# Second expert layer: weighting and residual inside the expert loop, slots summed by TensorE, final norm on VectorE alone

## The chip, the cores and the metric

One core of one Trainium2 chip runs the whole program. The metric is the device time of one execution in microseconds (us), the median of several runs. The profiled execution is a further one; its span runs from its first to its last instruction.

## The reference, cut to what matters

The model has four layers on x (8 x 256 tokens of 256 numbers): attention, a mixture of 4 experts (one per token), sparse attention, and a mixture of 8 experts (two per token). The change concerns mostly the last one:

```python
x = x + _L1_ffn_ref(_layernorm(x), ...)

logits = jnp.einsum('bsd,de->bse', x, Wg) + bg
topk_vals, topk_idx = jax.lax.top_k(logits, 2)
topk_w = jax.nn.softmax(topk_vals, axis=-1)
h = jax.nn.relu(jnp.einsum('bsd,edf->bsef', x, W1) + b1)
eo = jnp.einsum('bsef,efd->bsed', h, W2) + b2
sel = jnp.take_along_axis(eo, topk_idx[..., None], axis=2)
mixed = jnp.sum(sel * topk_w[..., None], axis=2)
y = mixed + x
mu = jnp.mean(y); var = jnp.mean(jnp.square(y - mu))
return gamma * (y - mu) * jax.lax.rsqrt(var + LN_EPS) + beta
```

The x inside is the normed one; the old x is added once more behind the norm. Top 2 of 8 gives weights that sum to 1.

## The kernel before, in words

The program runs five phases, each with a barrier at its end: setup, attention 0, expert layer 0, attention 1, expert layer 1. Every engine has its own instruction stream, written by hand, and engines wait for each other by semaphores. Both expert layers are built by `mixture` (L1020); what is said here is for layer 1 where the two differ.

**Routing.** VectorE norms the 16 tiles of 128 tokens (L1277, L1278), SP writes the normed rows to memory in four DMAs (L1133), TensorE computes the gate, and VectorE turns the choices into slots: each expert's tokens are packed into tiles of 128 slots, 39 tiles in layer 1 and 19 in layer 0. Three small tables come out: `source`, the token of each slot (L1373), `target`, the row of the result (L1372), and the expert of each tile (L1364). The weights of the two choices come out at L1315. In layer 1 VectorE then adds beta to the whole of x (L1392).

**Expert loop.** `tiles` (L1099) is the order for all engines. For a tile GpSimd gathers 128 normed rows from memory into one of two buffers (L1165) by an indirect DMA, four tiles ahead. TensorE turns them (L1498), two tiles ahead, and multiplies by W1 one tile ahead (L1509) and by W2 (L1538). ScalarE copies the turned rows (L1217) and the expert's W1 (L1224) and applies the activation (L1234). VectorE adds b1 (L1380) and, on the way out of PSUM, b2 (L1387). GpSimd scatters the result to its row by another indirect DMA (L1178). Each engine reads the expert's number from a table into a register ahead of its instruction.

In each iteration TensorE does: transposes of tile j+2, W1 of tile j+1, then W2 of tile j after `hT` of j and the result of j-1 (there is one PSUM buffer for results). VectorE does: b1 of tile j+1, then the result of tile j.

**Tail, layer 1.** When all scatters have landed, SP loads the results back, eight DMAs of 512 KB (L1140), four tiles of one slot each. VectorE mixes them into the normed rows with the weights (L1418), takes statistics (L1405, L1427, L1430) and an inverse root with one Newton step (`inverse_root`, L91, with ScalarE's square root at L1249). ScalarE also weighs two tiles of each later group (L1243) for GpSimd to add (L1186). ScalarE normalizes a group (L1256), GpSimd multiplies by gamma and adds x (L1192, L1195); the last group is finished by VectorE (L1443, L1447). SP writes the output (L1146, L1150). In layer 0 the tail is an addition (L1455) and statistics.

Of the kernel before, what the change touches and what calls it, by code (L numbers as in the profile page):

```python
# [26 lines left out]
P = 128  # L27
# [992 lines left out]
def mixture(nc, c, ins, layer):  # L1020
# [12 lines left out]
    LAST = NT // GROUP - 1  # L1033

    xn_dram = nc.dram_tensor(f"normed{layer}", [TOKENS, D], F32, kind="Internal").ap()
    ys_dram = nc.dram_tensor(f"results{layer}", [K * TOKENS + TILES * P, D], F32, kind="Internal").ap()
    with ExitStack() as st:
# [35 lines left out]
        xs = [sb(f"xs{p}", [P, D]) for p in range(2)]  # L1074
# [3 lines left out]
        y = [sb(f"y{p}", [P, D]) for p in range(2)]  # L1078

# [3 lines left out]
        if layer:  # L1083
            wts, gam, bet = sb("wts", [P, 2, NT]), sb("gam", [P, D]), sb("bet", [P, D])
            rstd2, shift = sb("rstd2", [P, NT]), sb("shift", [P, NT])
            names += " dif edif x_beta eps2 root2 rstd2 var2 shift z_step z_gamma z out weighed first z_last z_half"
        s = sems(nc, f"f{layer}", names)
        s["xs_in"], s["y_out"] = ([nc.alloc_semaphore(f"f{layer}_{n}{p}") for p in range(2)] for n in ("xs_in", "y_out"))
        s["back"] = [nc.alloc_semaphore(f"f{layer}_back{n}") for n in range(NT // GROUP)]
# [9 lines left out]
        def tiles(eng):  # L1099

            last = (TILES - 4) // 2 * 2
            yield 0, 0, 4
            yield 1, 1, 4
            with eng.Fori(1, last // 2) as n:
                yield 2 * n, 0, 4
                yield 2 * n + 1, 1, 4
            for j in range(last, TILES):
                yield j, j % 2, TILES - 1 - j

        def token_tiles(eng):  # L1110
# [7 lines left out]
            yield NT - 1, 1, False  # L1118

        @block.sync
        def _(sp):
# [8 lines left out]
            for n in range(NT // GROUP):  # L1131
                sp.wait_ge(s["xcopy"], (n + 1) * GROUP)
                sp.dma_start(xn_dram[n * GROUP * P:(n + 1) * GROUP * P, :].rearrange("(t p) d -> p t d", p=P),  # L1133
                             xn[:, n * GROUP:(n + 1) * GROUP, :]).then_inc(s["xn_out"], 16)
            for p in range(2):
                sp.wait_ge(s["y_out"][p], 16 * ((TILES + 1 - p) // 2))
            for n in range(NT // GROUP):
                for k in range(K):
                    first = k * TOKENS + n * GROUP * P
                    sp.dma_start(back[:, k, n * GROUP:(n + 1) * GROUP, :],  # L1140
                                 ys_dram[first:first + GROUP * P, :].rearrange("(t p) d -> p t d", p=P)).then_inc(s["back"][n], 16)
            if layer:
                tokens_out = c.out.rearrange("b (t p) d -> p (b t) d", p=P)
                for n in range(LAST):
                    sp.wait_ge(s["z"], n + 1)
                    sp.dma_start(tokens_out[:, n * GROUP:(n + 1) * GROUP, :], c.x[:, n * GROUP:(n + 1) * GROUP, :]).then_inc(s["out"], 16)  # L1146
                for n in range(2):
                    half = slice(LAST * GROUP + 2 * n, LAST * GROUP + 2 * (n + 1))
                    sp.wait_ge(s["z_half"], n + 1)
                    sp.dma_start(tokens_out[:, half, :], c.x[:, half, :]).then_inc(s["out"], 16)  # L1150
                sp.wait_ge(s["out"], 16 * (LAST + 2))

        @block.gpsimd
        def _(pool):
# [6 lines left out]
            def gather(j, p):  # L1162
                if j >= 2:
                    pool.wait_ge(s["xsT_ps"], j - 1)
                nc.gpsimd.indirect_dma_start(out=xs[p][:, :], out_offset=None, in_=xn_dram[:, :],  # L1165
                                             in_offset=bass.IndirectOffsetOnAxis(ap=source[:, j:j + 1], axis=0)
                                             ).then_inc(s["xs_in"][p], 16)

            pool.wait_ge(s["xn_out"], 16 * (NT // GROUP))
            pool.wait_ge(s["routed"], 2)  # L1170
            for j in range(4):
                gather(j, j % 2)
# [435 lines left out]
```

## Time and profile before

| | |
|---|---|
| time, median of 3 runs | 1087.38 us (1086.91 to 1087.67) |
| span of the profiled execution | 1086.2 us |
| its own time, with what lies around the span | not recorded; the median is 1.18 us above the span |
| mean granted TensorE clock | 0.859 |
| busy in the whole span | TensorE 805.1 us (74%), VectorE 658.5 (61%), ScalarE 454.5 (42%), GpSimd 439.4 (40%) |
| second expert layer | routing from 830.8, expert loop from 884.4 to 1034.7, tail to the end |

### The profile page before, as it was taken

The page shows a single profiled execution, that of the slowest core. Times are in us where ns is not written, and L with a number is a line of the kernel's source. Part 1 is how long each engine was busy: PE and PEld are TensorE (multiplying, and loading weights), DVE is VectorE, ACT ScalarE, POOL GpSimd, SP SyncE. Part 2 cuts the span into 40 slices and gives each one's busy share as a digit, 9 for nine tenths or more (in the row PEclk, how much of TensorE's full clock was granted, in tenths as well). Part 3 has the DMA queues.
Part 4 walks back from the last instruction along what each step waited for, and adds up shares of the span by engine and source line. Part 5 has one row for each costly group of instructions (what it writes and reads, how often), then busy time and mean ns, then how long its engine had stood idle before and what let it go on. Part 6 is the DMA issues. An engine that isn't in the chain of part 4 may idle for free. (4 is left out here: it accounts for less than half of the span.)

```text
span 1086.2 us, 19597 instructions
## 1 busy us (share of the span) xinstructions
PE 805.1 (74%) x6105; PEld 607.3 (56%) x6107; DVE 658.5 (61%) x1702; ACT 454.5 (42%) x744; POOL 439.4 (40%) x416
## 2 busy tenths in 40 slices
PE   2667877878785589999266789889885449999900
PEld 1424544555443589999243556656554449999800
DVE  4477788888957612222425798979976752323358
ACT  4414434444341254444041666656562125555421
POOL 1005566656892022221040354545453035555434
PEclk9868899999996589999775998989996569999955
DMA  6054445344411111110236544544312102222251
GB/s 184 22 146 130 100 87 138 99 117 105 119 41 40 58 40 34 39 38 26 87 85 129 138 127 118 140 117 135 100 45 69 58 29 69 72 68 72 59 182 60
DMA packets 126242, 95.73 MB, mean 88 GB/s; under 512 B 14325, under 2 KB 119061, under 8 KB 125974
## 3 DMA queue, kind: packets, MB, share of 16 engines
q1 hardware_dynamic: 104454, 60.30, 21.9%
q10 hardware_dynamic: 16160, 19.47, 5.5%
q0 software_dynamic: 5568, 15.21, 4.6%
q8 instruction: 31, 0.51, 0.2%
q14 instruction: 29, 0.24, 0.1%
HBM read 67.62 MB, written 27.14 MB: 87 GB/s over the span
## 5 line engine op out<-in xcount | busy, mean ns | idle before, releaser
L629 ACT ACTIVATE a_pt<-ps 128x512 f32<-128x512 f32 x256 | 144.9, 598 | 216.3 <-PE ps L921 200.2
L463 POOL TENSOR_TENSOR a_pt<-a_pt,a_counts 128x512 int32<-128x512 int32 x128 | 166.8, 1326 | 124.7 <-ACT a_pt L629 124.2
L1509 PE MATMUL ps<-f_xsT,f_w 128*128 128x128 f32 x1232 | 150.4, 279 | 0.0
L901 PE MATMUL ps<-a_ks,a_qs 96*128 96x256 bf16 x512 | 99.9, 306 | 63.3 <-DVE a_m L714 42.5
L1509 PEld LDWEIGHTS ps<-f_xsT,f_w 128*128 128x128 f32 x1232 | 145.8, 196 | 0.1
L1538 PE MATMUL ps<-w,f_hT 128*128 x616 | 142.8, 380 | 1.6 <-DVE f_y L1387 1.6
L1380 DVE TENSOR_TENSOR f_hT<-ps,f_b 128x512 f32<-128x512 f32 (+1 forms) x58 | 50.2, 866 | 136.5 <-PE ps L1509 136.5
L1178 POOL DMA_INDIRECT results<-f_y,f_target x58 | 57.4, 989 | 161.3 <-DVE f_y L1387 161.3
L1538 PEld LDWEIGHTS ps<-w,f_hT 128*128 128x128 f32 x616 | 112.6, 190 | 15.3 <-issue 2.4
L921 PE MATMUL ps<-a_qs,a_ks 99*128 99x256 bf16 (+1 forms) x512 | 97.3, 285 | 27.9 <-DMA a_qs<-maxima 17.0
L751 DVE RECIPROCAL a_sums<-a_sums 128x128 f32<-128x128 f32 x128 | 112.8, 918 | 6.6 <-ACT a_out L583 6.6
L722 DVE TENSOR_REDUCE a_m<-ps 128x8 f32<-128x512 f32 x128 | 81.3, 677 | 55.9 <-PE ps L901 54.7
L714 DVE CUSTOM_DVE_ANT_0 ps<-ps,a_floor 128x256 f32<-128x256 f32 x256 | 100.3, 452 | 16.7 <-issue 16.6
L901 PEld LDWEIGHTS ps<-a_ks,a_qs 96*128 96x128 bf16 x512 | 42.5, 104 | 117.7 <-DVE a_m L714 64.1
L1165 POOL DMA_INDIRECT f_xs<-normed,f_source x58 | 60.0, 1035 | 107.0 <-DVE f_source L1373 81.0
L1224 ACT COPY f_w<-w 128x1024 f32 (+1 forms) x58 | 76.6, 1325 | 28.4 <-issue 18.4
L921 PEld LDWEIGHTS ps<-a_qs,a_ks 99*128 99x128 bf16 (+1 forms) x512 | 46.0, 101 | 64.7 <-ACT a_pt L629 21.9
L1234 ACT ACTIVATE f_hT<-f_hT 128x512 f32<-128x512 f32 (+1 forms) x58 | 44.6, 770 | 86.1 <-DVE f_hT L1380 86.1
L1387 DVE TENSOR_TENSOR f_y<-ps,f_b 128x256 f32<-128x256 f32 x58 | 24.6, 425 | 88.1 <-PE ps L1538 88.1
L948 PE MATMUL ps<-a_pt,a_vz 128*32 128x256 f32 x1024 | 70.2, 393 | 4.7 <-POOL a_pt L463 3.4
L948 PE MATMUL ps<-a_pt,den_ones 128*32 128x256 f32 x1024 | 70.3, 393 | 0.0
L471 POOL TENSOR_TENSOR a_sums<-a_sums,a_times 128x256 f32<-128x256 f32 x32 | 23.3, 728 | 106.1 <-DVE a_sums L751 105.9
(221 smaller groups left out, 1246.4 us busy)
## 6 DMA issues: line engine op xcount, KB each, us to landing
w<-in_L_ffn_W ACTq DMA_DIRECT2D x32, 512.0 KB, 3.9
parts<-a_parts SPq DMA_DIRECT2D x32, 384.0 KB, 3.0
a_qs<-parts SPq DMA_DIRECT2D x192, 64.0 KB, 2.9
a_ks<-parts SPq DMA_DIRECT2D x192, 64.0 KB, 2.8
w<-results SPq DMA_DIRECT2D x12, 512.0 KB, 6.3
a_ctx<-in_ctx SPq DMA_DIRECT2D x16, 256.0 KB, 3.2
normed<-f_xn SPq DMA_DIRECT2D x8, 512.0 KB, 2.9
x<-in_x ACTq DMA_DIRECT2D x1, 2048.0 KB, 17.6
```

Of the source, the lines that this page charges most:

```text
L463: nc.gpsimd.tensor_tensor(bits, bits, counts[p][:, :], ALU.mult).then_inc(s["p"], 1)
L629: nc.scalar.activation(pt[:, n % PB, :], ps_st[:, n % 2, :], ACT.Exp).then_inc(s["p" if sparse else "exp"], 1)
L714: op = nc.vector.tensor_tensor_reduce(out=scores, in0=scores, scale=1.0, scalar=-2 * NEG, op0=ALU.add, op1=ALU.max, in1=floor[:, t, :], ac ...
L722: nc.vector.tensor_reduce(dst, src, AX.X, ALU.max).then_inc(s["max"], 1)
L751: nc.vector.reciprocal(quarter, quarter).then_inc(s["rec"], 1)
L901: op = nc.tensor.matmul(ps_s[:, n % 2, t * S:(t + 1) * S], qs[p][0:SROWS, head(n), t * P:(t + 1) * P], ks[p][0:SROWS, head(n), :], start=T ...
L921: op = nc.tensor.matmul(ps_st[:, n % 2, t * S:(t + 1) * S], ks[p][0:KROWS, head(n), t * P:(t + 1) * P], qs[p][0:KROWS, head(n), :], start= ...
L948: op = nc.tensor.matmul(out, lhs, rhs, start=start, stop=stop, tile_position=(0, 32 * g), skip_group_check=not sparse)
L1165: nc.gpsimd.indirect_dma_start(out=xs[p][:, :], out_offset=None, in_=xn_dram[:, :], in_offset=bass.IndirectOffsetOnAxis(ap=source[:, j:j + ...
L1224: nc.scalar.copy(w1[p][:, :], c.w1[:, bass.ds(e * (KT * F), KT * F)]).then_inc(s["w1"], 1)
L1509: op = nc.tensor.matmul(ps_h[p][:, f * P:(f + 1) * P], w1[p][:, k * F + f * P:k * F + (f + 1) * P], xsT[p][:, k, :], start=k == 0, stop=k ...
L1538: op = nc.tensor.matmul(ps_y, hT[p][:, f, :], c.w2[:, bass.ds(e * (FT * D) + f * D, D)], start=f == 0, stop=f == FT - 1)
```

## The change

- The rows of normed tokens in memory get two more columns in layer 1, the token's two weights; SP writes them with one more DMA behind the normed rows, and GpSimd waits for it before its first gather. The gather thus brings a slot's row and its weights.
- VectorE computes before the loop which choice each slot is (`chosen`). In the loop, per tile, `own` adds b2 to the gathered row, takes the slot's weight (two operations on one column), and scales the sum; `result` then is PSUM times the weight plus that, in one operation. What is scattered is w * (W2 h + b2 + row).
- Gather buffers go from two to four, in both layers, and `tiles` unrolls by four. A gather waits for the tile four back to be turned, and in layer 1 for its `own`.
- Beta is added to x in eight pieces of two tiles, after the results of tiles 3 and 32 to 38.
- In the tail the two slots of two tiles (a unit, one PSUM bank) are summed by two matmuls with the identity. SP loads one slot and ScalarE's queue the other, in eight DMAs of 256 KB each. VectorE takes statistics from PSUM, centres and multiplies by gamma from PSUM in between the steps of the inverse root, and applies the root and adds x. ScalarE computes only the roots; GpSimd does nothing in the tail. The output goes out in eight pieces of two tiles.

```diff
-    xn_dram = nc.dram_tensor(f"normed{layer}", [TOKENS, D], F32, kind="Internal").ap()
+    UNIT = 2
+    W = D + (2 if layer else 0)
+    xn_dram = nc.dram_tensor(f"normed{layer}", [TOKENS, W], F32, kind="Internal").ap()
...
-        xs = [sb(f"xs{p}", [P, D]) for p in range(2)]
+        xs = [sb(f"xs{q}", [P, W]) for q in range(4)]
...
-            last = (TILES - 4) // 2 * 2
-            yield 0, 0, 4
-            yield 1, 1, 4
-            with eng.Fori(1, last // 2) as n:
-                yield 2 * n, 0, 4
-                yield 2 * n + 1, 1, 4
+            last = (TILES - 4) // 4 * 4
+            for j in range(4):
+                yield j, j, 4
+            with eng.Fori(1, last // 4) as n:
+                for q in range(4):
+                    yield 4 * n + q, q, 4
             for j in range(last, TILES):
-                yield j, j % 2, TILES - 1 - j
+                yield j, j % 4, TILES - 1 - j
...
+            if layer:
+                sp.wait_ge(s["wts"], 1)
+                sp.dma_start(xn_dram[:, D:W].rearrange("(t p) k -> p t k", p=P), wts[:, :, :]).then_inc(s["w_out"], 16)
             for p in range(2):
                 sp.wait_ge(s["y_out"][p], 16 * ((TILES + 1 - p) // 2))
...
+                for n in range(NT // UNIT):
+                    load_back(sp, 0, n, UNIT)
                 tokens_out = c.out.rearrange("b (t p) d -> p (b t) d", p=P)
-                for n in range(LAST):
+                for n in range(NT // UNIT):
                     sp.wait_ge(s["z"], n + 1)
...
-            def gather(j, p):
-                if j >= 2:
-                    pool.wait_ge(s["xsT_ps"], j - 1)
+            def gather(j):
+                q = j % 4
+                if j >= 4:
+                    pool.wait_ge(s["xsT_ps"], j - 3)
+                    if layer:
+                        pool.wait_ge(s["own"], j - 3)
...
             pool.wait_ge(s["xn_out"], 16 * (NT // GROUP))
+            if layer:
+                pool.wait_ge(s["w_out"], 16)
...
-                for n in range(LAST):
-                    add(n + 1)
-                    group = slice(n * GROUP, (n + 1) * GROUP)
-                    pool.wait_ge(s["z_step"], (n + 1) * GROUP)
-                    nc.gpsimd.tensor_tensor(xn[:, group, :], xn[:, group, :], gam[:, :].unsqueeze(1).broadcast_to([P, GROUP, D]), ALU.mult
...
+                nc.scalar.activation(rstd[:, :], rstd[:, :], ACT.Sqrt)
+                for p in range(2):
+                    act.wait_ge(s["y_out"][p], 16 * ((TILES + 1 - p) // 2))
+                for n in range(NT // UNIT):
+                    load_back(act, 1, n, UNIT)
...
+            def own(j, q, e):
+                dve.wait_ge(s["xsT_ps"], j + 1)
+                if not (isinstance(j, int) and j < 2):
+                    dve.wait_ge(s["y"], j - 1)
+                tile = bass.ds(j, 1)
+                nc.vector.tensor_tensor(rest[q % 2][:, :], xs[q][:, 0:D], b2[:, bass.ds(e * D, D)], ALU.add).then_inc(s["rest"], 1)
+                nc.vector.tensor_scalar(share[q % 2][:, 1:2], xs[q][:, D + 1:D + 2], chosen[:, 1, tile], None, ALU.mult).then_inc(s["share"], 1)
+                dve.wait_ge(s["share"], 2 * j + 1)
+                nc.vector.scalar_tensor_tensor(share[q % 2][:, 0:1], xs[q][:, D:D + 1], chosen[:, 0, tile], share[q % 2][:, 1:2],
+                                               ALU.mult, ALU.add).then_inc(s["share"], 1)
+                dve.wait_ge(s["share"], 2 * j + 2)
+                dve.wait_ge(s["rest"], j + 1)
+                nc.vector.tensor_scalar(rest[q % 2][:, :], rest[q % 2][:, :], share[q % 2][:, 0:1], None, ALU.mult).then_inc(s["own"], 1)
+
+            def result(j, q, e):
...
+                if layer:
+                    nc.vector.scalar_tensor_tensor(y[p][:, :], ps_y, share[p][:, 0:1], rest[p][:, :], ALU.mult, ALU.add).then_inc(s["y"], 1)
...
-                nc.vector.tensor_tensor(c.x[:, :, :], c.x[:, :, :], bet[:, :].unsqueeze(1).broadcast_to([P, NT, D]), ALU.add
-                                        ).then_inc(s["x_beta"], 1)
...
+            for j, q, ahead in tiles(dve):
                 if ahead:
-                    hidden(j + 1, 1 - p, expert(j + 1))
-                result(j, p, expert(j))
+                    e = expert(j + 1)
+                    hidden(j + 1, 1 - q % 2, e)
+                    if layer:
+                        own(j + 1, (q + 1) % 4, e)
+                result(j, q, expert(j))
+                if layer and isinstance(j, int) and (j == 3 or final <= j < final + NT // 2 - 1):
+                    first = 0 if j == 3 else 2 * (j - final + 1)
+                    nc.vector.tensor_tensor(c.x[:, first:first + 2, :], c.x[:, first:first + 2, :],
+                                            bet[:, :].unsqueeze(1).broadcast_to([P, 2, D]), ALU.add).then_inc(s["mix"], 1)
...
+            def centre(t):
+                nc.vector.scalar_tensor_tensor(xn[:, t, :], summed(t), c.mv[:, t, 0:1], gam[:, :], ALU.subtract, ALU.mult
+                                               ).then_inc(s["centred"], 1)
...
+                dve.wait_ge(s["eps2"], n + 1)
+                centre(n * GROUP)
                 dve.wait_ge(s["root2"], n + 1)
...
+                step(nc.vector.reciprocal(r, r))
+                centre(n * GROUP + 1)
...
+                for t in range(n * GROUP, (n + 1) * GROUP):
+                    op = nc.vector.scalar_tensor_tensor(c.x[:, t, :], xn[:, t, :], rstd2[:, t:t + 1], c.x[:, t, :], ALU.mult, ALU.add)
...
+                pe.wait_ge(s["y"], TILES)
+                for n in range(NT // UNIT):
+                    pe.wait_ge(s["back"][n], 16 * K)
+                    for k in range(K):
+                        op = nc.tensor.matmul(c.ps[:, n, :], c.ident[:, :],
+                                              back[:, k, n * UNIT:(n + 1) * UNIT, :].rearrange("p t d -> p (t d)"),
+                                              start=k == 0, stop=k == K - 1)
+                    op.then_inc(s["sum_ps"], 1)
```

## Rows read from the trace of the kernel before

**Rows 1.** The page's first line.
```profile
span 1086.2 us, 19597 instructions
```

**Rows 2.** Chain of waits, second expert layer: start, us, what (x instructions).
```profile
930.96 1.79 PE ps L1509 x16
...
934.69 1.79 PE ps L1509 x16
...
1034.99 2.40 DMA results<-f_y,f_target
```

**Rows 3.** Timeline: first gather of layer 0, then start of layer 1's loop.
```profile
379.33 1.17 POOL L1165 DMA_INDIRECT f_xs<-normed,f_source  x1 [35.29 <-DVE f_source L1373]
...
859.13 0.17 DVE L1315 TENSOR_TENSOR f_wts<-f_wts 128x16 f32<-128x16 f32 x1
...
877.18 4.43 DVE L1392 TENSOR_TENSOR x<-x,f_bet 128x4096 f32<-128x4096 f32 x1
877.97 4.54 POOL L1165 DMA_INDIRECT f_xs<-normed,f_source  x1 [45.68 <-DVE f_source L1373]
...
886.12 3.54 PE L1509 MATMUL ps<-f_xsT,f_w 128*128 128x128 f32 x16
```

**Rows 4.** Timeline: about one period of layer 1's loop.
```profile
1010.12 1.04 ACT L1224 COPY f_w<-w 128x1024 f32 x1 [0.34 <-issue]
...
1011.30 0.69 DVE L1380 TENSOR_TENSOR f_hT<-ps,f_b 128x512 f32<-128x512 f32 x1 [1.58 <-PE ps L1509]
...
1013.12 0.42 DVE L1387 TENSOR_TENSOR f_y<-ps,f_b 128x256 f32<-128x256 f32 x1 [1.13 <-PE ps L1538]
...
1013.83 0.99 POOL L1178 DMA_INDIRECT results<-f_y,f_target  x1 [1.56 <-DVE f_y L1387]
...
1014.73 1.89 PE L1538 MATMUL ps<-w,f_hT 128*128 x8
...
1015.13 0.97 POOL L1165 DMA_INDIRECT f_xs<-normed,f_source  x1 [0.30 <-issue]
```

**Rows 5.** Timeline: layer 1's tail, with its first and last VectorE work.
```profile
1042.81 1.79 DVE L1418 SCALAR_TENSOR_TENSOR f_xn<-w,f_wts,f_xn 128x256 f32<-128x256 f32 x4 [8.10 <-DMA w<-results]
1044.64 0.75 DVE L1405 BATCH_NORM_STATS2 stat<-f_xn 128x6 f32<-128x256 f32 x2
...
1047.91 0.38 DVE L1427 BATCH_NORM_AGGREGATE mv<-stat 128x2 f32<-128x6 f32 x4
...
1051.92 2.33 POOL L1192 TENSOR_TENSOR f_xn<-f_xn,f_gam 128x1024 f32<-128x1024 f32 x1 [3.71 <-ACT f_xn L1256]
1052.14 4.87 DVE L1418 SCALAR_TENSOR_TENSOR f_xn<-w,f_wts,f_xn 128x256 f32<-128x256 f32 x2
1054.33 2.40 POOL L1195 TENSOR_TENSOR x<-f_xn,x 128x1024 f32<-128x1024 f32 x1
...
1081.96 0.88 DVE L1447 SCALAR_TENSOR_TENSOR x<-f_xn,f_rstd,x 128x256 f32<-128x256 f32 x2
```

**Rows 6.** Groups by line: busy us, mean ns of one, idle before (us).
```profile
L1278 DVE TENSOR_SCALAR f_xn<-x,mv,f_rstd x12 | 4.9, 407 | 0.0
...
L1443 DVE SCALAR_TENSOR_TENSOR f_xn<-f_xn,mv,f_gam 128x256 f32<-128x256 f32 x4 | 1.8, 480 | 0.0
...
L1437 DVE SCALAR_TENSOR_TENSOR f_shift<-mv,f_rstd 128x4 f32<-128x4 f32 x3 | 0.5, 161 | 0.1
```

**Rows 7.** DMA issues: KB each, median us from issue to landing.
```profile
mask<-in_mask ACTq DMA_DIRECT2D x1, 512.0 KB, 6.6
...
f_wg<-in_L_ffn_Wg SPq DMA_DIRECT2D x1, 8.0 KB, 1.8
```

**Rows 8.** Windows: us, busy (instructions) per engine, granted clock, DMA share, GB/s.
```profile
846.00:850.00 4.00, 4.00 (x23) 4.00 (x22) 2.65 (x8) 1.12 (x3) 0.00 (x0) 0.50 0.38 131
...
889.40:889.60 0.20, 0.20 (x3) 0.20 (x3) 0.00 (x0) 0.00 (x0) 0.00 (x0) 0.87 0.00 0
...
1040.00:1042.00 2.00, 0.00 (x0) 0.00 (x0) 0.00 (x0) 0.00 (x0) 0.00 (x0) 0.50 1.09 379
```

More of the change, by code:

```diff
@@ L1078, in mixture @@
         y = [sb(f"y{p}", [P, D]) for p in range(2)]
+        rest = [sb(f"rest{p}", [P, D]) for p in range(2)] if layer else None
         back = c.w1[:, 0:C * D].rearrange("p (k t d) -> p k t d", k=K, d=D)
@@ L1231, in _ @@
             rows_in(1, 1)
-            for j, p, ahead in tiles(act):
+            for j, q, ahead in tiles(act):
+                p = q % 2
                 act.wait_ge(s["h"], j + 1)
@@ new lines, in _ @@
+            if not layer:
+                for n in range(NT // GROUP):
+                    group = slice(n * GROUP, (n + 1) * GROUP)
+                    dve.wait_ge(s["back"][n], 16)
+                    nc.vector.tensor_tensor(c.x[:, group, :], c.x[:, group, :], back[:, 0, group, :], ALU.add).then_inc(s["mix"], 1)
+                    dve.wait_ge(s["mix"], n + 1)
+                    for t in range(n * GROUP, (n + 1) * GROUP):
+                        nc.vector.bn_stats(c.stat[:, t, :], c.x[:, t, :]).then_inc(s["stat"], 1)
+                return
@@ new lines, in _, with step, statistics @@
+            summed = lambda t: c.ps[:, t // 2, t % 2 * D:(t % 2 + 1) * D]
+            roots = [0]
+            def step(op):
+                op.then_inc(s["rstd2"], 1)
+                roots[0] += 1
+            def statistics(n):
+                for t in range(n * GROUP, (n + 1) * GROUP):
+                    if t % UNIT == 0:
+                        dve.wait_ge(s["sum_ps"], t // UNIT + 1)
+                    nc.vector.bn_stats(c.stat[:, t, :], summed(t)).then_inc(s["stat2"], 1)
+                dve.wait_ge(s["stat2"], (n + 1) * GROUP)
@@ L1451, in _ @@
-            for n in range(NT // GROUP):
-                group = slice(n * GROUP, (n + 1) * GROUP)
-                dve.wait_ge(s["back"][n], 16 * K)
-                if not layer:
-                    nc.vector.tensor_tensor(c.x[:, group, :], c.x[:, group, :], back[:, 0, group, :], ALU.add).then_inc(s["mix"], 1)
-                    dve.wait_ge(s["mix"], n + 1)
-                    statistics(n * GROUP, (n + 1) * GROUP, c.x)
-                else:
-                    for t in range(n * GROUP, (n + 1) * GROUP, 2):
-                        mixed(t)
-                    deviations(n)
-                    normed(n)
+            def centre(t):
+                nc.vector.scalar_tensor_tensor(xn[:, t, :], summed(t), c.mv[:, t, 0:1], gam[:, :], ALU.subtract, ALU.mult
+                                               ).then_inc(s["centred"], 1)
@@ L1528, in _ @@
             hidden(0, 0)
-            for j, p, ahead in tiles(pe):
+            for j, q, ahead in tiles(pe):
+                p = q % 2
                 e = expert(j)
                 if ahead > 1:
-                    turn_rows(j + 2, p)
+                    turn_rows(j + 2, (q + 2) % 4)
                 if ahead:
```

156 lines of the change are left out of this document (66 added, 90 removed).

## The prediction, made before the changed kernel was run

> **What bounds the kernel now.** The span of the profiled execution is 1086.2 us [rows 1]; the three timed runs have a median of 1087.38 us, 1.18 more, and I take that remainder as unchanged. The edits lie in the two expert layers, and all that the chain of waits has of them at its end lies in the second, so I read the chain first, from that layer's start. The reader is to see four pieces: one gather issue on GpSimd, 4.54 us long [rows 3]; then TensorE alone, tile after tile, with a period of 3.73 us (930.96 to 934.69) [rows 2]; then a last scatter that lands 2.40 us after its start at 1034.99 [rows 2]; and a tail of VectorE [rows 5]. Then I read the timeline of each piece.
>
> At the **start of the loop** [rows 3] VectorE adds beta to all of x from 877.18 for 4.43 us, to 881.61. The gather issue beside it ends at 882.51, 0.90 after that. The first gather issue of the other expert layer, with no such neighbour, takes 1.17. So the addition holds GpSimd back, and almost all of the issue is still to do when it is over. TensorE's first dense block can start only at 886.12.
>
> In the **loop** [rows 4] VectorE is free for over half of each period: 0.69 us for the hidden layer, 0.42 for the result. TensorE wants the result of a tile, which ends at 1013.54, only at 1014.73.
>
> In the **tail** [rows 5] VectorE works from 1042.81 to 1082.84 (1081.96 + 0.88), 40.03 us for four groups of four tiles, 10 each. Two instructions take 4.87 from 1052.14, to 1057.01; GpSimd multiplies from 1051.92 and adds until 1056.73. Four of the same instructions take 1.79 elsewhere, two so 0.9: VectorE loses 4 us here, and the pattern comes three times.
>
> **The change, part by part.** *Beta.* The 4.43 us addition becomes eight of 512 columns, each about 0.69 (as the 512-column addition of [rows 4]), behind results in the loop, where VectorE is idle for 1.5 us before the next hidden layer. The first gather issue should then take 1.17: 3.37 earlier. Bounds: 0, if the 4.54 had another reason, and 3.6, if it takes the 0.97 of [rows 4]. I take 3.37, because the end of the issue follows VectorE's end.
>
> The Trainium skill, "SBUF — State Buffer", section "Who interferes with whom", says that an instruction with two SBUF inputs contends with GpSimd's reads, but infers that descriptor generation needs the write side, so that such an addition would not delay it. By that the start would gain nothing and the sum would be 3.4 smaller. The row of 4.54 speaks for contention at the reads of the issue.
>
> *Work per slot.* Each tile gets an addition of 256 columns (0.42), two operations on one column (0.16 each), a scaling of 256 columns (0.41), and a result of 0.48 instead of 0.42 [rows 4, 6]. Unlinked instructions start about 0.08 before the one ahead ends (the pair of 0.88 against 0.48 each, [rows 5, 6]), linked ones some 0.04 after. From the start of the hidden layer: 0.72 + 0.34 + 0.20 + 0.20 + 0.41 + 0.04 = 1.9, and a load of the expert's number, which I put at 0.3 from the 0.34 of issue that ScalarE shows ahead of its own [rows 4]. The result starts 2.2 after the hidden layer, where it now starts 1.82 after it, and ends at 2.7. TensorE wants it at 3.43 (1014.73 - 1011.30). So all of it is hidden, with 0.7 to spare; were that cover gone, each 0.1 us would cost 3.7 us over 37 tiles. At the last two tiles it is not hidden: 0.4 for the late result, 2 x 0.06 for the longer ones, 0.3 for the last scatter's issue, whose neighbour is now the last addition of beta (it ends 0.6 after the result, and 0.9 of the issue is left). Sum +0.8, bounds 0 and 1.5.
>
> *Weights to memory.* They are written in 2048 pieces of 8 bytes by a DMA behind the normed rows on SP's queue, where nothing else waits until the scatters are done; GpSimd waits for it before its first gather. They are ready at 859.30, the gather starts at 877.97 [rows 3]: 18.7 us. Nothing in the trace has such pieces. Nearest: the mask, 2048 pieces of 256 bytes, lands in 6.6; the gate's weights, 256 pieces, land in 1.8, which eight times over is 14.4 [rows 7]. By both it is hidden; I take 0.
>
> *Four gather buffers, loops of four tiles*, in both layers: 0 either way, as TensorE sets the period and gathers only come earlier. *Transfers:* sixteen loads of 256 KB in place of eight, half of them moved to ScalarE's queue behind a root that loads its table early; ScalarE has nothing else to do then, and SP's outputs queue behind its half of the loads, issued long before VectorE has a result. 0.
>
> *Loads of the results.* They start as now. The first MB releases VectorE at 1042.81 [rows 5]; at 379 GB/s [rows 8] half of it is there 1.4 earlier. So the first unit (two tiles, both slots) is ready at 1041.4, and one more every 1.4 us.
>
> *Sums on TensorE.* A unit has the columns of the block of 16 instructions that takes 1.79 at the full clock [rows 2] and 3.54 at the low one [rows 3]. In the tail the granted clock is 0.50, the lower level, 1.2 GHz [rows 8]. At the loop's start it rose at 889.45 (0.87 in the stretch from 889.40, [rows 8]), 3.3 us after the dense block began. So unit 0 takes 3.54, to 1045.0, and unit 1 ends between 1046.7 and 1047.6; I take 1047.2. From then on a unit takes 1.8 and TensorE stays ahead of VectorE.
>
> *VectorE's tail.* From a group's first centring: four centrings with four steps of the root in between (4 x (0.40 + 0.10)), 0.06 of waits, four final operations (4 x 0.40 + 0.08): 3.74 to their end. The next group's statistics start 0.08 before that; four take 1.41 (twice 0.75, less an overlap), the aggregates 0.38, the variance 0.17 (as [rows 6]), waits 0.13. One group is 5.75, against 10 now. First centring: 1047.2 + 0.05 + 0.75 + 0.68 = 1048.7. End: 1048.7 + 3 x 5.75 + 3.74 = 1069.7, against 1082.84: 13.1 earlier. ScalarE's root lies beside the first centring. GpSimd has no arithmetic left to hold VectorE. What is late next is VectorE's own chain; the last output follows it as now.
>
> Sum: -3.4 + 0.8 - 13.1 = -15.7. Span 1070.5, with 1.18 more **1071.7 us**.
>
> **The rivals.** (a) *The clock stays low in the tail.* TensorE was busy without a gap from 846 to 850 and was granted 0.50 [rows 8], in the short matmuls of the gate; against it stands the rise at 889.45. Then unit 7 ends at 1041.4 + 8 x 3.54 = 1069.7, the last group's centring starts at 1071.2 and the end is 1074.9, 5.2 later: 1076.9.
>
> (b) *No gain at the start*, since something else made the first issue long: 1075.1. Against it speaks the other layer's 1.17. The Trainium skill's inference above leads here.
>
> (c) *The loop takes the gain back.* VectorE's new steps read two SBUF operands while GpSimd issues two indirect DMAs per tile. In the tail VectorE waits for whole GpSimd instructions [rows 5]. If it so waits for the issues too, a cycle closes: result, 0.29, scatter issue 0.99, addition 0.42, gather issue 0.97, one-column step 0.16, scaling 0.41, load 0.3, result 0.48: 4.02 us against 3.73. For 37 tiles that is 10.7 more: 1082.4; half of it, 1077. Against it: at the start the issue needed its reads only ahead of its last 0.90.
>
> The same page of the Trainium skill says that whoever issues first keeps the shared ports for the whole instruction; by that rule the loop would have this longer period. No row of this kernel shows VectorE behind an indirect issue.
>
> (d) *Slower:* the same cycle, with a longer load of the expert's number inside it. It decides from 0.42 us per tile on (15.7 / 37), a period of 4.15, so when the load takes 0.45 instead of 0.3. At 0.6 the period is 4.32: 0.59 x 37 = 21.8 more, 1093.5.
>
> (e) *The pieces of 8 bytes are late*, so that the weights don't come along with the rows for free. Beyond 18.7 us the cost is one for one; at 24 us 5.3: 1077.0.
>
> **How the numbers follow.** Forecast 0.56, (a) 0.11, (b) 0.08, (c) 0.13, (d) 0.06, (e) 0.03, and 0.03 for a mixture that ends within 0.2% of before, which is about what a measurement of this kernel can tell from no change (2.2 us). Faster: 0.56 + 0.11 + 0.08 + 0.13 + 0.03 = 0.91. The forecast's own range is 1068.5 to 1074: the bounds of the start (-0.2), of the last tiles (-0.8, +0.7), of unit 1 (0.5 either way), 1 us for how long the clock stays low at the loop's new start, and 0.3 per group for waits that I don't see. The range takes in (a), (b), (e) and half of (c): 1068.5 to 1081.
>
> **What will show it.** First gather issue near 1.2 us, first dense block near 882.7; period 3.73, TensorE never waiting for a result but at the last tile; additions of beta near 0.7 in VectorE's gaps; the first unit's matmuls slow and the later ones quick; VectorE's groups 5.7 to 5.9 apart, no instruction of it over 0.5 there; its last operation some 15.7 us before 1082.84. The prediction is wrong if the period grows, if VectorE waits for sums in the later groups, or if GpSimd waits for the weights.

## The result, and the profile after

The changed kernel takes 1068.32 us in the median of four runs (1066.74 to 1069.36), against 1087.14 for the kernel before beside it: a ratio of 0.9827 (95% interval 0.9807 to 0.9846). That is 0.2 us below the low end of the predicted range. One execution of e16, further down, took 1241.07 us at a mean granted clock of 0.667, where its others had 0.872 to 0.879; it is left out. The first line of the page after, answering [rows 1]:

```profile
span 1066.5 us, 19891 instructions
```

The span is 19.7 us shorter, 4.0 more than the forecast sum of 15.7. Split at the first loads of each stage on SP's queue, the second expert layer (from the load of the gate's weights to the end) went from 255.39 us (1086.2 - 830.81) to 239.69 (1066.5 - 826.81), 15.70 less, as the sum had it; over the profiles in the table further down it is 16.3 on average, so a part of that agreement is luck. The other 4.0 lie ahead of it: 3.4 in attention 1, whose code the change does not touch (287.63 to 284.19), and 0.6 before that. The two parts are read one after the other.

**Second expert layer.** The start of its loop, to compare with [rows 3], by the timeline:

```profile
873.67 1.04 POOL L1179 DMA_INDIRECT f_xs<-normed,f_source  x1 [45.37 <-DVE f_source L1365]
878.33 3.62 PE L1540 MATMUL ps<-f_xsT,f_w 128*128 128x128 f32 x16
```

The first gather issue takes 1.04 instead of 4.54. From the layer's start to the first dense block it is 51.52 us instead of 55.31: 3.79 less, where the forecast had 3.37; 0.30 of it lies ahead of the issue (46.86 us after the layer's start instead of 47.16). One turn of the loop, to compare with [rows 4]:

```profile
895.61 0.69 DVE L1372 TENSOR_TENSOR f_hT<-ps,f_b 128x512 f32<-128x512 f32 x1 [1.07 <-PE ps L1540]
896.22 0.41 DVE L1382 TENSOR_TENSOR f_rest<-f_xs,f_b 128x256 f32<-128x256 f32 x1
897.05 0.35 DVE L1389 TENSOR_SCALAR f_rest<-f_rest,f_share 128x256 f32<-128x256 f32 x1
897.79 0.48 DVE L1399 SCALAR_TENSOR_TENSOR f_y<-ps,f_share,f_rest 128x256 f32<-128x256 f32 x1 [0.39 <-DVE f_rest L1389]
898.19 0.68 DVE L1426 TENSOR_TENSOR x<-x,f_bet 128x512 f32<-128x512 f32 x1
898.55 1.18 POOL L1194 DMA_INDIRECT results<-f_y,f_target  x1 [1.47 <-DVE f_y L1399]
899.03 1.89 PE L1570 MATMUL ps<-w,f_hT 128*128 x8
899.35 0.69 DVE L1372 TENSOR_TENSOR f_hT<-ps,f_b 128x512 f32<-128x512 f32 x1 [0.47 <-PE ps L1540]
```

The result starts 2.18 us after the hidden layer (forecast 2.2) and ends at 898.27; TensorE takes it up at 899.03 without a wait, 0.76 later (forecast 0.7). This is the turn of tile 3, written out ahead of the loop proper, and one of the best. In the loop proper, tiles 4 to 31, the result starts 2.27 to 2.48 us after the hidden layer and ends 0.45 to 0.66 ahead of TensorE's next use, as here (932.19 to 932.64):

```profile
931.71 0.48 DVE L1399 SCALAR_TENSOR_TENSOR f_y<-ps,f_share,f_rest 128x256 f32<-128x256 f32 x1 [0.56 <-DVE f_rest L1389]
932.64 1.89 PE L1570 MATMUL ps<-w,f_hT 128*128 x8
```

TensorE waits for a result only ahead of the last tile, and the rest of the loop keeps its 3.73 us. The pieces of 8 bytes, by the view of DMA issues (KB each, us from issue to landing), are no hindrance; they were issued at 855.38 and the gather came at 873.67:

```profile
normed<-f_wts SPq DMA_DIRECT2D x1, 16.0 KB, 3.7
```

From the first dense block to the issue of the results' loads it is 152.39 us instead of 151.29: 1.1 more, where the last tiles were forecast at 0.8; over the same profiles this stretch takes 151.2 to 151.7 us before and 151.5 to 152.5 after. The tail, to compare with [rows 5]:

```profile
1030.72 4.07 SPq L1129 DMA_DIRECT2D w<-results  x8
1038.43 0.76 DVE L1451 BATCH_NORM_STATS2 stat<-ps 128x6 f32<-128x256 f32 x2 [10.01 <-PE ps L1580]
1040.71 0.76 DVE L1451 BATCH_NORM_STATS2 stat<-ps 128x6 f32<-128x256 f32 x2 [1.52 <-PE ps L1580]
1042.13 0.48 DVE L1460 SCALAR_TENSOR_TENSOR f_xn<-ps,mv,f_gam 128x256 f32<-128x256 f32 x1
...
1047.76 0.48 DVE L1460 SCALAR_TENSOR_TENSOR f_xn<-ps,mv,f_gam 128x256 f32<-128x256 f32 x1
...
1061.34 1.67 DVE L1484 SCALAR_TENSOR_TENSOR x<-f_xn,f_rstd,x 128x256 f32<-128x256 f32 x4 [0.39 <-DVE f_rstd L1480]
```

VectorE waits for sums twice and then never again. Its groups come 5.63 us apart (forecast 5.75, before 10). From the loads' issue to its last operation 32.29 us pass instead of 45.43: 13.14 less, forecast 13.1. TensorE's first sums run at the lower clock, the later ones at the full one (the granted clock stands behind the engines):

```profile
1036.00:1037.00 1.00, 1.00 (x2) 0.33 (x1) 0.00 (x0) 0.00 (x0) 0.00 (x0) 0.50 1.09 355
1040.00:1041.00 1.00, 1.00 (x4) 0.44 (x3) 0.29 (x1) 0.00 (x0) 0.00 (x0) 1.00 1.10 346
```

**Attention 1.** Batch 3 shows what became shorter. SyncE writes the maxima to memory (L416), waits until they have landed, and loads them (L418); TensorE's scores (L921) wait for that load. Rows of the timeline before, then after:

```profile
642.90 1.71 SPq L416 DMA_DIRECT2D maxima<-a_mp  x4
647.21 0.28 SPq L418 DMA_DIRECT2D a_qs<-maxima  x1
...
649.84 0.39 PE L921 MATMUL ps<-a_qs,a_ks 104*128 104x256 bf16 x2 [2.13 <-DMA a_qs<-maxima]
```

```profile
642.37 1.77 SPq L416 DMA_DIRECT2D maxima<-a_mp  x4
645.26 0.28 SPq L418 DMA_DIRECT2D a_qs<-maxima  x1
...
647.87 0.39 PE L921 MATMUL ps<-a_qs,a_ks 104*128 104x256 bf16 x2 [0.96 <-DMA a_qs<-maxima]
```

From the first write to the load (the "stretch" below) it is 4.31 us before and 2.89 after. TensorE's wait is 1.17 shorter. Before, its clock then falls to the lower level for a while, after it does not; the windows (the column behind the engines is the granted clock), before and after:

```profile
652.00:658.00 6.00, 6.00 (x28) 4.22 (x29) 2.77 (x5) 1.52 (x3) 0.00 (x0) 0.55 0.25 70
```

```profile
652.00:658.00 6.00, 6.00 (x61) 4.24 (x60) 5.07 (x8) 4.17 (x8) 2.59 (x3) 1.00 0.28 75
```

The queues of the same stretch (packets, MB, share of 16 engines) tell why. Before (642.9 to 647.2), and after (642.3 to 645.3):

```profile
q1 hardware_dynamic: 467, 0.19, 17.9%
q8 instruction: 1, 0.02, 1.6%
```

```profile
q1 hardware_dynamic: 488, 0.20, 26.4%
```

Before, a load of code (queue q8: one packet, 0.02 MB) runs beside the small packets of the maxima; after, none does. The experiments settle whether that is the cause.

### The profile page after: what moved, and what is told of

Same layout as the page of the kernel before. It is cut to its first block and busy times, and to the rows that moved or that the text cites. A ratio compares the mean times of both kernels' runs of the same rounds, so it can differ in the third digit from the quotient of the medians.

```text
span 1066.5 us, 19891 instructions
## 1 busy us (share of the span) xinstructions
PE 818.8 (77%) x6138; PEld 612.7 (57%) x6139; DVE 688.5 (65%) x1862; ACT 445.7 (42%) x727; POOL 421.5 (40%) x407
## 5 line engine op out<-in xcount | busy, mean ns | idle before, releaser
L921 PE MATMUL ps<-a_qs,a_ks 99*128 99x256 bf16 (+1 forms) x512 | 97.0, 284 | 25.9 <-DMA a_qs<-maxima 14.5
L921 PEld LDWEIGHTS ps<-a_qs,a_ks 99*128 99x128 bf16 (+1 forms) x512 | 45.9, 101 | 61.7 <-ACT a_pt L629 21.9
L948 PEld LDWEIGHTS ps<-a_pt,den_ones 128*32 128x32 f32 x1024 | 34.5, 114 | 24.0 <-issue 3.4
## 6 DMA issues: line engine op xcount, KB each, us to landing
a_ctx<-in_ctx SPq DMA_DIRECT2D x16, 256.0 KB, 3.1
```

The costliest lines, as they stand in the source:

```text
L921: op = nc.tensor.matmul(ps_st[:, n % 2, t * S:(t + 1) * S], ks[p][0:KROWS, head(n), t * P:(t + 1) * P], qs[p][0:KROWS, head(n), :], start= ...
L948: op = nc.tensor.matmul(out, lhs, rhs, start=start, stop=stop, tile_position=(0, 32 * g), skip_group_check=not sparse)
```

## The experiments

Kernels timed together (e1 to e4, e5 to e8, e9 to e12, e13 to e16) share the runs of the kernel before beside them. First, how far one kernel differs from itself, and the part of the change in the first expert layer.

**e1, e2: the two kernels again**, unedited.

> The kernel before, unchanged, for the spread of the stages that the change doesn't touch. In the first profile the second attention took 287.6 us (543.2 to 830.8) and in the changed kernel's 284.2, and the low clock from 652 to 658 us of the former is gone in the latter. Theory A (chance: a late transfer of the maxima in one execution lets the clock fall): the second attention of this profile lies anywhere from 284 to 288, and the time varies by some 3 us from run to run. Theory B (the old code always has it): 287 to 288 again, with the same fall of the clock near 652. The second expert layer takes 255.4 us to the span's end in both.

> The changed kernel, unchanged. Both theories: the second expert layer takes 239.7 us again, 15.7 less than before. Theory A: the second attention lies anywhere from 284 to 288 and the ratio to before tends to 1 - 15.7/1087 = 0.9856. Theory B: 284 again, and the ratio stays near 0.983.

Measured: 1087.95 us (ratio to the shared runs 1.0001, 0.9984 to 1.0018) and 1069.46 (0.9823, 0.9799 to 0.9847). Single runs of the kernel before lie between 1084.4 and 1092.7 here, and between 1082.0 and 1092.7 in all. The second layer took 254.76 and 238.51 us. So the size of the whole gain is no chance of one set of runs, and it is more than the second layer's 16. The long stretches of attention 1 came again in e1 and stayed away in e2 (the table below).

**e3: the first expert layer as before** (two buffers, loop of two), the rest changed.

```diff
-            last = (TILES - 4) // 4 * 4
+            last = (TILES - 4) // NB * NB
...
+    NB = 4 if layer else 2
```

> The changed kernel, but with the first expert layer as before: two gather buffers, loop of two tiles. Theory A and also a theory that the first expert layer's edit is worth nothing: same time as the changed kernel within 0.2%, the second expert layer 239.7 us. Theory C (the longer unrolled code or the gathers of the first expert layer shift what comes after and so bring the second attention its 3.4 us): the second attention is back at 287 to 288, the time 3 us longer.

Measured: 1068.91 (0.9834, 0.9810 to 0.9857). By itself it says that the first layer's edit is worth nothing. Its profile said otherwise: stretches of 3.9 to 4.7 us in batches 2 to 5, as in the kernel before. This contradiction led to e10 to e15.

**e4: beta in one piece**, ahead of the loop, as before.

```diff
-                if layer and isinstance(j, int) and (j == 3 or final <= j < final + NT // 2 - 1):
+                if False:
...
+                nc.vector.tensor_tensor(c.x[:, :, :], c.x[:, :, :], bet[:, :].unsqueeze(1).broadcast_to([P, NT, D]), ALU.add
+                                        ).then_inc(s["mix"], 1)
```

> The changed kernel with beta added in one piece of 4.4 us ahead of the loop, as before, and no pieces in the loop. If that addition held the first gather issue back: the first issue takes about 4.5 us instead of 1.04, TensorE's first dense block starts 3.4 later, the last scatter's issue is 0.2 shorter; the second expert layer 242.9 us, 3.2 more. If the long first issue had another reason (rival b): first issue 1.0 to 1.2, 239.5 us.

Measured: 1072.92 (0.985, 0.9825 to 0.9874), 3.5 above e2. By the timeline the issue is long again:

```profile
876.77 4.43 DVE L1410 TENSOR_TENSOR x<-x,f_bet 128x4096 f32<-128x4096 f32 x1
877.30 4.81 POOL L1179 DMA_INDIRECT f_xs<-normed,f_source  x1 [45.34 <-DVE f_source L1365]
```

**e9: a reduction at the place of that addition**, of the same columns and one operand.

```diff
+                nc.vector.tensor_reduce(unread[:, :], c.x[:, :, :], AX.X, ALU.add)
```

> The changed kernel with one reduction of all of x (4096 columns, one operand in SBUF, result read by nobody) on VectorE at the place where the kernel before has its addition of beta (4096 columns, two operands in SBUF). Theory: the first gather issue was held because the addition reads two operands in SBUF; a reduction of about the same length reads one, so the first issue stays near 1.04 us and the first dense block starts as early as in the changed kernel: 1069. Rival: any long work of VectorE there holds the issue: some 4.5 us, and the time 3.4 more, 1072.

Measured: 1067.76 (0.9814, 0.9789 to 0.9838). VectorE is as long at work, and the issue is not held:

```profile
872.17 4.42 DVE L1411 TENSOR_REDUCE f_unread<-x 128x16 f32<-128x4096 f32 x1
872.69 1.03 POOL L1180 DMA_INDIRECT f_xs<-normed,f_source  x1 [45.36 <-DVE f_source L1366]
```

So it is not VectorE's being busy that holds the issue. The reduction differs from the addition in two ways: it reads one operand in SBUF, and it writes 16 columns instead of 4096. The kernel before tells them apart. Its addition for the hidden layer reads one operand in SBUF and one in PSUM and writes 512 columns (1011.30 to 1011.99, [rows 4]); the issue beside it is not held:

```profile
1011.30 0.97 POOL L1165 DMA_INDIRECT f_xs<-normed,f_source  x1 [0.30 <-issue]
```

All 35 such issues took 0.95 to 0.97. So it is the second operand in SBUF.

**e5: the kernel before without GpSimd's multiplication by gamma and addition of x** in the first three groups, whose output lacks both; SP's outputs wait for ScalarE instead.

```diff
-                    nc.gpsimd.tensor_tensor(xn[:, group, :], xn[:, group, :], gam[:, :].unsqueeze(1).broadcast_to([P, GROUP, D]), ALU.mult
-                                            ).then_inc(s["z_gamma"], 1)
-                    pool.wait_ge(s["z_gamma"], n + 1)
-                    nc.gpsimd.tensor_tensor(c.x[:, group, :], xn[:, group, :], c.x[:, group, :], ALU.add).then_inc(s["z"], 1)
```

> The kernel before, without GpSimd's multiplication by gamma and its addition of x + beta for the first three groups of four tiles (their outputs lack both). Theory: in the tail of the kernel before, VectorE's pairs of 4.87 us instead of 0.9 stand because GpSimd's arithmetic holds the access to SBUF; three pairs of some 4 us. Without that arithmetic the pairs take 0.9, the groups of the tail come some 6 us apart instead of 10, VectorE ends some 12 us earlier: near 1076. Rival: the pairs are long for another reason (what they wait for arrives late): no change, 1088. By the theory, what stays between this kernel and the changed one is 3.4 us at the start of the loop and little else.

Measured: 1078.87 (0.9912, 0.9884 to 0.994), 7.9 less; by the profile the second layer took 246.32, 9.1 less than before. The pairs are short now; another addition of GpSimd still stretches the four instructions ahead of them, from 1.79 to 2.88:

```profile
1051.52 2.88 DVE L1412 SCALAR_TENSOR_TENSOR f_xn<-w,f_wts,f_xn 128x256 f32<-128x256 f32 x4
...
1055.10 0.87 DVE L1412 SCALAR_TENSOR_TENSOR f_xn<-w,f_wts,f_xn 128x256 f32<-128x256 f32 x2
```

That GpSimd's arithmetic made the pairs long is shown. The expected 12 us were too many: the groups came 6.94 apart where that other addition stayed beside them, and 5.92 apart at the end. From the loads' issue to VectorE's last operation it is 35.59 us, 9.84 less than before. So of the tail's 13.1 us nearly 10 are GpSimd's arithmetic; the other 3.3 are what else is new in the tail (weights applied in the loop, sums on TensorE, the order of VectorE's steps), and no run splits them.

**e6, e7: work that keeps TensorE busy** ahead of the sums (e6, the first two lines), and ahead of the slots' matmuls (the other lines) and, four times, of the first dense block of both layers too (e7).

```diff
+                for _ in range(8):
+                    nc.tensor.matmul(c.ps[:, 7, :], c.ident[:, :], c.w2[:, 0:512], start=True, stop=True)
...
+            for _ in range(11 if layer else 5):
+                nc.tensor.matmul(c.ps[:, 0, :], c.ident[:, :], c.x[:, 0:2, :].rearrange("p t d -> p (t d)"), start=True, stop=True)
```

> The changed kernel with eight matmuls of 512 columns into a bank that is free, right behind the last tile's second matmul, so that TensorE is not idle until the first results are loaded. Theory: unit 0 of the sums takes 3.7 us because the clock had fallen to its lower level after a gap; with work ahead of it the clock is 1.00, unit 0 takes 1.8, unit 1 ends when its loads are there: VectorE's second statistics start some 1.8 to 2.6 us earlier, and so does the end; 1066 to 1067. Rival: the second statistics wait for the loads anyway: no change, 1069.

> As the run before, and in both expert layers matmuls whose result nobody reads ahead of the matmuls that place the slots (eleven in the second layer, five in the first) and four ahead of the first dense block. Theory: the first dense block then runs at the full clock, 1.8 instead of 3.6 us, and the matmuls of the slots faster: 1.5 to 2.5 us less in each of the two layers, some 1063 in all. Rival: the extra matmuls stand in the way of the real ones, or the clock falls again before the first gather lands: no gain, or a loss of 1 us.

Measured: 1065.93 (0.9787, 0.9752 to 0.9823; single runs from 1058.1 to 1069.8) and 1059.93 (0.9746, 0.9715 to 0.9777). In e6 the second statistics start 7.70 us after the loads' issue (1040.36 - 1032.66) instead of 9.99, inside the forecast 1.8 to 2.6. In e7 the first dense block of the second layer takes 1.95 us:

```profile
874.02 1.95 PE L1540 MATMUL ps<-f_xsT,f_w 128*128 128x128 f32 x16
```

Its second layer took 235.37, 4.3 less than in the changed kernel. The first layer gave only 0.5 (199.97 to 199.50), where 1.5 to 2.5 were expected. It is the fastest version here. Its median gains more than its two edits explain (some 9 us against e2, from other runs); attention 1 took 280.6 in its profile, and how much of that would come again is open.

**e8, e16: more of VectorE's work per tile**, 1024 and 256 columns (MORE is 4 or 1).

```diff
+                nc.vector.tensor_tensor(extra[q][:, :, :], xs[q][:, 0:D].unsqueeze(1).broadcast_to([P, MORE, D]), b2[:, 0:MORE * D].rearrange("p (m d) -> p m d", d=D), ALU.add)
```

> The changed kernel with one more addition of 1024 columns per tile on VectorE, ahead of the steps on the slot's weight and residual; nobody reads its result. It reads two operands in SBUF, beside GpSimd's issues. By the rows, 512 columns take 0.69 and 256 take 0.41, so 1024 some 1.25 us. Theory (0.76 us to spare per tile, and no cycle with GpSimd): the result is 0.49 us late per tile, over 37 tiles 18 us, and 1 to 2 us at the last two tiles: 1087 to 1090. Rival 1 (more than 1.25 us to spare): no change, 1069. Rival 2 (VectorE and GpSimd exclude each other for whole instructions): far more, 0.49 and 1 us of the issues on top, above 1105.

> The changed kernel with one more addition of 256 columns per tile on VectorE ahead of the steps on the slot's weight and residual (0.42 us; nobody reads it). Theory: 0.76 us to spare at the result, and VectorE's own turn of some 3.2 us against a period of 3.73: hidden but for the last two tiles, where it costs 0.2 to 0.7; 1069 to 1070, and the shift of the code is the changed kernel's own. Rival (VectorE's turn is already full): 0.2 to 0.4 us per tile, 8 to 15 us more.

Measured: 1099.39 (1.0115, 1.0087 to 1.0142) and 1072.80 (0.9866, 0.983 to 0.9902). Both cost more than the theory had: 30 us more than the changed kernel instead of 18 to 20, and 3.8 us of the second layer in the profile of e16 (against e14's) instead of 0.2 to 0.7. A turn of e8:

```profile
931.97 0.48 DVE L1402 SCALAR_TENSOR_TENSOR f_y<-ps,f_share,f_rest 128x256 f32<-128x256 f32 x1 [0.45 <-DVE f_rest L1392]
932.98 0.69 DVE L1374 TENSOR_TENSOR f_hT<-ps,f_b 128x512 f32<-128x512 f32 x1 [0.53 <-issue]
933.59 1.22 DVE L1384 TENSOR_TENSOR f_extra<-f_xs,f_b 128x1024 f32<-128x1024 f32 x1
934.02 1.62 POOL L1181 DMA_INDIRECT f_xs<-normed,f_source  x1 [0.30 <-issue]
936.39 0.48 DVE L1402 SCALAR_TENSOR_TENSOR f_y<-ps,f_share,f_rest 128x256 f32<-128x256 f32 x1 [0.39 <-DVE f_rest L1392]
937.12 1.99 PE L1573 MATMUL ps<-w,f_hT 128*128 x8 [0.42 <-DVE f_y L1402]
```

VectorE's own turn is the period (4.42 here, 4.99 in the next turn, where the issue takes 2.01): besides its instructions it has gaps of 0.5 ahead of the result and of the hidden layer. The 0.76 us of the turn shown above are not all to spare. TensorE waits for the result here, and still starts 0.25 after its end (936.87 to 937.12). Taken from the 0.45 to 0.66 of the changed kernel's loop proper, that leaves 0.2 to 0.4 per tile, and so even the 0.42 of e16 cost some.

**e10: the kernel before with the loop of four in the first expert layer**, nothing else; the same instructions are executed.

```diff
-            last = (TILES - 4) // 2 * 2
+            NB = 2 if layer else 4
+            last = (TILES - 4) // NB * NB
...
+            with eng.Fori(1, last // NB) as n:
+                for q in range(NB):
+                    yield NB * n + q, q % 2, 4
```

> The kernel before with one edit: in the first expert layer the loop over slot tiles has four tiles per turn instead of two, as in the changed kernel (still two gather buffers, the same instructions executed). Theory: this makes TensorE's code longer by some hundreds of instructions, so the loads of code that come every 256 instructions fall elsewhere in attention 1; in the kernel before they fall on the transfers of the maxima in batches 2 to 5, which then land 1.0 to 1.9 us later. So the stretch from the first of these transfers to the load of the maxima falls from 4.0 to 4.7 us to some 2.9 in these batches, attention 1 is some 3 us shorter, and the time is 1085 instead of 1088. Rival: the gather buffers (their place in SBUF) or chance make the difference: the stretches stay at 4.0 to 4.7 and the time at 1088.

**e11, e12: the kernel before with 64 (shown) or 128 matmuls of one column**, where TensorE is idle at the end of the first expert layer.

```diff
+            if not layer:
+                for _ in range(64):
+                    nc.tensor.matmul(c.ps[:, 7, 0:1], c.before[:, :], c.ones[:, 0:1], start=True, stop=True)
```

> The kernel before with 64 matmuls of one column at the end of TensorE's work in the first expert layer, where TensorE is idle for 17 us; nobody reads them. They shift the code of attention 1 by 128 instructions, half of a load of code. Theory of the code loads: the loads fall elsewhere, the stretches of the maxima in batches 2 to 5 fall to some 2.9 us, the time to about 1085. Rival: no change, 1088.

> As the run before with 128 matmuls: a shift of 256 instructions, a whole load of code, so that the loads fall at the same places as in the kernel before. Theory of the code loads: the stretches of the maxima stay at 4.0 to 4.7 us, the time at 1088, some 3 us more than with 64. Rivals (the added matmuls help by themselves, by the clock or otherwise): as with 64.

Measured together: e10 1084.26 (0.9962, 0.9942 to 0.9982), e11 1085.63 (0.9967, 0.9952 to 0.9983), e12 1087.46 (0.9995, 0.9976 to 1.0014). The table has their stretches. In e12 the load of code is back beside the maxima of batches 2 to 5; in e10 and e11 no q8 load falls there.

**e13, e14, e15: the reverse, in the changed kernel**: e3 again, the changed kernel again, and the changed kernel with 48 such matmuls.

> The changed kernel with its first expert layer as before (two gather buffers, loop of two tiles), a second time. Theory of the code loads: the stretches of the maxima in batches 2 to 5 of attention 1 are 3.8 to 4.7 us, and the time is 2 to 4 us above the changed kernel's of the same call: 1071 to 1073. Rival (the first layer's edit is worth nothing in the time, whatever those stretches show): within 1 us of it.

> The changed kernel again, as the control of this call: 1068 to 1069, stretches of the maxima at 2.8 to 3.4 us.

> The changed kernel with 48 matmuls of one column at the end of TensorE's work in the first expert layer (nobody reads them), a shift of 96 instructions. Six more copies of a tile's code stand in that layer than before, some 70 instructions each, so about 160 beyond a whole number of loads of 256; with 96 more the loads of code fall about where they fell in the kernel before. Theory: the collisions come back in at least three of batches 2 to 5 (3.8 us and more), and the time rises by 2 to 4 us, to 1071 or 1072. Rival (the gather buffers, not the code, keep the changed kernel free of them): stretches at 2.9 us, 1068 to 1069.

Measured: 1070.74 (0.9839, 0.9807 to 0.987), 1067.11 (0.9817, 0.9778 to 0.9856), 1072.93 (0.9858, 0.9825 to 0.989). The collision came back in two of the four batches of e15, not three; one of them, by timeline and queues:

```profile
643.91 1.70 SPq L416 DMA_DIRECT2D maxima<-a_mp  x4
648.12 0.28 SPq L418 DMA_DIRECT2D a_qs<-maxima  x1
```

```profile
q8 instruction: 1, 0.02, 1.4%
```

All together (us; the stretches and stages from one profile each, the median from all runs; "these batches" is from the first write of batch 2's maxima to that of batch 6's):

| kernel | stretches, batches 2 to 5 | these batches | attention 1 | second layer | median |
|---|---|---|---|---|---|
| before | 4.03 4.31 4.52 4.72 | 123.5 | 287.6 | 255.4 | 1087.1 |
| e1 | 3.85 4.20 4.69 4.61 | 123.6 | 287.8 | 254.8 | 1088.0 |
| e12 | 4.30 4.64 4.16 4.77 | 122.2 | 284.9 | 256.0 | 1087.5 |
| e10 | 2.89 2.90 2.84 3.45 | 120.8 | 284.2 | 255.1 | 1084.3 |
| e11 | 3.34 2.90 2.83 2.83 | 120.1 | 286.9 | 255.9 | 1085.6 |
| after | 2.93 2.89 2.83 3.29 | 119.4 | 284.2 | 239.7 | 1068.3 |
| e2 | 2.93 2.90 2.83 3.35 | 120.4 | 285.9 | 238.5 | 1069.5 |
| e14 | 3.02 2.93 2.92 3.71 | 117.6 | 281.1 | 239.3 | 1067.1 |
| e3 | 3.86 4.41 4.53 4.70 | 123.5 | 287.1 | 239.4 | 1068.9 |
| e13 | 3.88 4.25 4.51 4.77 | 122.1 | 285.2 | 238.8 | 1070.7 |
| e15 | 2.88 4.21 4.23 3.28 | 123.0 | 288.3 | 239.3 | 1072.9 |

In these kernels a stretch is over 3.8 us where a q8 load fell in it, and only there. A single attention 1 varies by several us for other reasons. The four batches alone part the kernels cleanly: 122.1 to 123.6 us with four long stretches, 117.6 to 120.8 with none, 3.3 apart in the mean. The medians agree: e10's gain is 4.1 us (interval 2.0 to 6.3) and e11's 3.6 (1.8 to 5.2), each against the kernel before beside it. In the changed kernel the reverse is less sure: e13 is 3.6 above e14, with single runs that overlap (1068.1 to 1073.8 and 1063.3 to 1075.4), and e3 is not above e2, though its four batches took 3.1 us more than e2's.

## Why the prediction came out where it did

- **Where it failed:** "Four gather buffers, loops of four tiles, in both layers: 0 either way, as TensorE sets the period and gathers only come earlier." In the first expert layer the loop of four was worth 3 to 4 us in the kernel before (e10), not in the layer but after it; in the changed kernel the four batches show the same 3 us and the medians none (e3) or 3.6 (e13). It makes TensorE's code longer; the loads of code in attention 1 then come at other moments, and no longer beside the maxima of batches 2 to 5. That the code's length is the cause, and not the gather buffers or the added matmuls as such, e10 to e12 show: e10 adds no buffer, e11 lengthens TensorE's code alone, and 128 matmuls that nobody reads do nothing where 64 do. With the 3.6 of e11, the forecast of 1071.7 would have been 1068.1. Its range had no allowance for stages that the edits only shift. The bounds that it lists come to 2.5 us downward without the waits per group and to 3.4 with three of them, where 1068.5 lies 3.2 below the forecast.
- **Start of the loop:** -3.79 against -3.37. The mechanism was right, shown by e4 and e9; the 0.4 more is mostly the 0.30 ahead of the issue, which the forecast did not have. The Trainium skill, "SBUF — State Buffer", section "Who interferes with whom", names a reduction as harmless and an addition with both inputs in SBUF as contending with GpSimd's reads: the runs agree (1.03 and 4.81). Its inference that descriptor generation would escape such an addition, the rival (b), does not hold for an indirect DMA's issue: the measurement decides.
- **Work per slot:** hidden, but with less to spare than the forecast 0.7: 0.45 to 0.66 in the loop proper, of which 0.25 pass between the result's end and TensorE's start in any case (e8). The load of the expert's number was sized too short: the gap ahead of the result is 0.31 to 0.56, not 0.3. Rivals (c) and (d) did not come, though the load passed the 0.45 of (d): VectorE does not wait for whole issues. The issues beside an addition of two SBUF operands grow from 0.97 to 1.18, and behind them VectorE's second one-column step is late by about 0.1 (0.34 after the first instead of 0.24). The same section of the Trainium skill has a rule, written for VectorE's two-port modes, that whoever issues first gets the ports for the whole instruction. If it held for these additions too, VectorE would stand for about 1 us per issue; no row shows that.
- **Last tiles:** +1.1 against +0.8, within its bounds.
- **Tail:** -13.14 against -13.1. The stretched pairs were GpSimd's doing (e5). The low clock at the first sums (0.50, then 1.00 from 1040), unit 0's late end and the quick ones after it came as described: two waits, then groups 5.63 apart. Rival (a), a clock that stays low, did not come; e6 shows that work ahead of the sums removes even the first slow unit.
- **Weights to memory:** landed in 3.7 us, hidden. Rival (e) did not come.

What stays open: why e3 showed no loss in its median, though its four batches took longer; why e15 lost 5.8 us against e14 with two collisions (its four batches took 5.4 more in the one profile); and how much of e7's gain is its own.

## What to carry to other kernels

Take the sum of a change for the stage that it edits, and allow some us more on either side for stages behind it: code that gets longer moves the loads of code, and one that falls beside a small transfer in the chain of waits makes that land late. Where a stage changes that nobody touched, look at the queues of the stretch that grew or shrank, and test by shifting the code alone, with a second shift as the control. Ahead of an issue on GpSimd that others wait for, keep VectorE off additions of two SBUF operands, or cut them into pieces behind the critical work.

## What the runs showed of the hardware that was not expected

One packet of code beside sixteen-KB writes of maxima delays their landing by 1.0 to 1.9 us (stretches of 3.85 to 4.84 against 2.83 to 2.96). In e7 one such packet fell in a stretch that took 2.83 all the same. It began 2.65 us after the first write, when every packet of the writes had begun (the last at 2.46). In all the long stretches some packets of the writes began only as the code packet, 0.9 to 1.6 us long, ended, and the last write landed 0.3 to 1.2 us behind them. In batch 3 before, the code packet ran from 1.99 to 3.07 us after the first write, and these came behind it (645.95 to 647.21):

```profile
q1 hardware_dynamic: 6, 0.00, 1.7%
```

The loads on the queue named q14, half as large, leave the stretch at 2.8 to 3.3 when one comes, and at 2.8 to 3.7 when two do. A transfer of 2048 pieces of 8 bytes lands in 3.7 us. A gather issue that starts beside an addition of two SBUF operands ends 0.8 to 0.9 us after that addition (so 4.54 and 4.81 beside 4.43; 1.62 beside 1.22), and a reduction of 4.42 does not hold it at all (1.03).
